# First layer's recurrence on small TensorE tiles with a new step order, and attention's scaling on GpSimd

## The chip, the cores and the metric

The kernel runs on one core of a Trainium2 chip (trn2). The metric is the time of one execution in device microseconds. Three runs of the kernel before are shown with their median; one further execution was recorded by the hardware profiler.

## What is computed

The input x has 2 x 1024 rows of 256 numbers. Two blocks follow each other, each of the form x + layernorm(block(layernorm(x))). The first block (called the first layer here) is gated linear attention with 8 heads and a SwiGLU feed-forward; the second is attention with 16 heads, then a mixture of 16 experts of which each row takes 4, plus a shared one. The change is in the first layer's recurrence and in the softmax of the second block's attention:

```
def step(S, inp):                       # one chunk of 64 rows; per head, keys of 16, values of 32
    qc, kc, vc, gc = inp
    b = cumsum(gc, axis=-2)
    qe = qc * exp(b)
    A = einsum('bhik,bhjk->bhij', qe, kc * exp(-b)) * mask
    o = einsum('bhck,bhkv->bhcv', qe, S) + einsum('bhij,bhjv->bhiv', A, vc)
    S = exp(bl)[..., None] * S + einsum('bhck,bhcv->bhkv', kc * exp(bl - b), vc)

scores = where(causal, einsum('bqnd,bknd->bnqk', q, k) * scale, -1e9)
p = softmax(scores, axis=-1)
attn = einsum('bnqk,bknd->bqnd', p, v)
```

Everything is float32. Most products are made of three products of split operands (a high and a low part), in `product3`.

## The kernel before

Three functions run one behind the other, each in a block of its own that all engines enter and leave together: `gla_layer`, `attention_layer` and `experts`.

**`gla_layer`** works in eight units of 256 rows: unit u holds 128 rows of two tiles, in four chunks of 64 for the recurrence. The 128 partitions of q, k and the gates hold 8 heads of 16 keys. Every unit goes through the same steps, each named and given to one engine. Four tables (`TENSOR_AT`, `SCALAR_AT`, `VECTOR_AT`, `GPSIMD_AT`) give every step a place, `START` gives every unit an offset, and `ORDER` sorts all steps of all units of an engine by the sum. So each engine has one fixed order, and several units are in work at a time. A step waits on the step counters of the engines that it depends on (`after`). `BANK` gives each PSUM result one of eight banks, and `EMPTIED` names the steps that must have read the bank's last content.

The steps that matter here, for a unit: `xi` (L352) transposes the input, `inbn`, `inag`, `ine`, `inr`, `innb` make its statistics (`inr` is a power -0.5 on GpSimd, L277), `xcp` copies it to `x`, `inh0/1` normalise it, `hT` transposes it, `hhi` and `hlo` split it. `z`, `q`, `k`, `v`, `gate` are its projections. From `z` come the logs of the decays and their sum `cum`, then `eb`, `enb` (exponentials), `qe` = q times eb, `ke`, `kd` (L597, `ke` times the chunk's last eb). `kdT` transposes kd, `kdc` copies it. Then:

- `dS` (L389): keys by values of each chunk, four products of 64 rows, 128 stationary and 256 moving columns. All 8 x 8 head pairs are computed; `dsm0/1` (VectorE) keep the 8 blocks that belong together with the mask `bmask`, 128 x 512 each.
- `S0` to `S3` (L600): the state after each chunk, 128 x 256.
- `qbd0` to `qbd3` (GpSimd, L296): qe of a chunk repeated for 8 heads and masked with `hmask`, 128 x 512 each.
- `A0`, `A1` (L397): two products each with 128 rows, 64 stationary columns (ke of a chunk) and 512 moving columns (qbd); `atm0/1` mask them with the triangle `tri`.
- `o` (L407, L411): for every chunk and half of the heads, one product of the state before the chunk (128 x 128 stationary) with qe, and four of v with atm (64 rows, 32 stationary columns) that add to it.
- `osq0/1`, `osum`, `lno`, `ro`, `rosg`, `og0/1`: the norm and gate of o; `oghi`, `oglo`, `wo`; then the feed-forward with `h2T`, `gu0` to `gu5`, `dn0` to `dn5`, and the layer's end with `nxT`, `nyT`.

A float32 product leaves two records in the trace. At the start GpSimd makes 28 constants one by one; TensorE waits for all of them ahead of `xi` and VectorE ahead of its first step. ACT splits the layer's weights in four parts, ahead of `hhi` (part 0), `kdc` (1, 2) and `osq0` (3), VectorE their low parts ahead of `hlo`, `dsm0` and `rosg`. `x` has four buffers; a unit's buffer comes free when the sync engine's store of it has landed.

**`attention_layer`** loops over eight pairs of heads; a turn has 32 steps of 128 queries (2 batches x 2 heads x 8, t = 0 to 7), with 128 (t + 1) keys. Step s on its engines: `score` (TensorE), `mask` (L1192) and `max` (VectorE), `exp` (ScalarE, which also sums), `inv` (L1208, reciprocal) and `norm` (L1213, scaling of the probabilities, in place) on VectorE, `turn` (L1079, transposes on TensorE), `turnhi` and `turnlo` (split), and `pv`. The places in the table `WHEN` order the steps of three engines over the 32 steps, shifted against each other; GpSimd has no part in it. `qk`, `v` and `oproj` are the projections, through one PSUM bank `J` with the splits `qkhi`, `qklo` (L1179, L1181). Turns 1 to 6 run in a hardware loop, the first and the last are written out.

Of the kernel before, what the change touches and what calls it, by code (L numbers as in the profile page):

```python
# [77 lines left out]
def gla_layer(nc, ctx, sb, sem, psum, keep, dram):  # L78
# [6 lines left out]
    with st:  # L85
# [3 lines left out]
        def gsem(name):  # L89
# [12 lines left out]
        hblk, tri, hmask, bmask = tb("ghblk", [P, P]), tb("gtri", [P, 64]), tb("ghmask", [P, 8]), tb("gbmask", [P, 8, 32])  # L102
        notfirst = tb("gnotfirst", [P, W])
        xf, x, xa = ([tb(f"g_{n}{k}", [P, 2, D]) for k in range(r)] for n, r in (("xf", 2), ("x", 4), ("xa", 3)))
# [5 lines left out]
        qbd, atm, dsm = tb("g_qbd", [P, 4, 8, 64]), tb("g_atm", [P, 2, 8, 64]), tb("g_dsm", [P, 2, 2, D])  # L110
        S = [tb(f"g_S{k}", [P, 4, D]) for k in range(4)]
# [8 lines left out]
        s_x, s_x1 = [gsem(f"x_loaded{k}") for k in range(2)], [gsem(f"x1_stored{k}") for k in range(4)]  # L120
        s_small, s_win = gsem("small_weights_loaded"), [gsem(f"weights_loaded{k}") for k in range(4)]
        s_const, s_cols, s_z = gsem("constants"), gsem("columns"), gsem("gate_weights")
        s_whi, s_wlo = gsem("weights_hi"), gsem("weights_lo")
        CONSTS = 28
        x1_rows = dram["x1"].rearrange("p c n -> p (c n)").rearrange("p (t n) -> p t n", n=D)

        TENSOR_AT = {"xi": 0, "hT": 13.7, "z": 21.4, "q": 23.08, "k": 24.64, "v": 27.35, "gate": 28.46, "kdT": 34.77, "dS":
# [3 lines left out]
        SCALAR_AT = {"xcp": 5.26, "inh0": 11.2, "inh1": 16.19, "hhi": 20.25, "abs": 27.21, "e": 28.89, "ln": 29.82, "eb":  # L131
# [76 lines left out]
        def _(sp):  # L208
# [5 lines left out]
            def store_x1(u):  # L214
                after(sp, (u, "x1"))
                sp.dma_start(x1_rows[:, 2 * u:2 * u + 2, :], x[u % 4][:]).then_inc(s_x1[u % 4], 16)
# [27 lines left out]
            for k in range(4):  # L244
                sp.wait_ge(s_x1[k], 16 * 2)
# [1819 lines left out]
```

## Time and profile before

| | us |
|---|---|
| median of 3 runs (lowest, highest) | 1661.25 (1658.25, 1664.02) |
| profiled execution, its own time | 1655.7 |
| its span in the trace | 1653.9 |
| mean granted TensorE clock, share of full | 0.955 |
| TensorE busy (matmul) | 1534.4 (93%) |
| VectorE busy | 1166.0 (70%) |
| ScalarE busy | 859.1 (52%) |
| GpSimd busy | 250.2 (15%) |

PE stands for TensorE's matmuls, PEld for its weight loads, DVE for VectorE, ACT for ScalarE, POOL for GpSimd, SP for the sync engine. Matmuls are pipelined, so the times of single ones overlap; a share of busy time is of a stretch in which several kinds of work lie. In a row of the timeline the first number is the start in us, the second the length; "x8" says how many instructions are merged in it. In a row of the groups, "busy us, mean ns of one" is followed by the idle time ahead of them and what ended it. A wait names who waited, for whom, the total in us, how often, and the longest.

### The profile page before, as it was taken

What the parts mean: (1) busy time and instruction counts of PE and PEld (TensorE: products, weight loads), DVE (VectorE), ACT (ScalarE), POOL (GpSimd) and SP (SyncE); (2) the same over time, 40 slices, a digit from 0 to 9 for tenths busy, and PEclk for the clock granted to TensorE, in tenths of its full rate; (3) what the DMA queues carried; (4) which work ended last, traced back from release to release, by engine and by line L of the source; (5) the groups of instructions that cost most, each with busy time, mean ns of one, the idle gap of its engine ahead of it and who ended that gap; (6) DMA issues with size and microseconds to landing.
All of it is one profiled execution on the core that took longest, in us unless ns stands there. A gap on an engine that the chain in (4) does not pass through costs nothing. (4 is left out here: it accounts for less than half of the span.)

```text
span 1653.9 us, 28746 instructions
## 1 busy us (share of the span) xinstructions
PE 1534.4 (93%) x9213; PEld 1289.3 (78%) x9213; DVE 1166.0 (70%) x2643; ACT 859.1 (52%) x2007; POOL 250.2 (15%) x296
## 2 busy tenths in 40 slices
PE   5899999689999999999999999999997787999988
PEld 3798898578888888888888888788886665777767
DVE  5466666489889788788888788888886677222225
ACT  4567776455555555565555555555553410355434
POOL 3232222000000000000000000000000301777760
PEclk8799899799999999999999999999999698999998
DMA  3000000100000000000000000000000471333336
GB/s 104 8 14 14 21 8 8 38 7 14 8 7 20 2 7 20 1 7 19 1 9 17 1 13 13 1 13 13 1 1 1 137 154 63 98 102 104 104 106 235
DMA packets 47817, 62.61 MB, mean 38 GB/s; under 512 B 13360, under 2 KB 34560, under 8 KB 47552
## 3 DMA queue, kind: packets, MB, share of 16 engines
q1 hardware_dynamic: 40096, 40.36, 8.0%
q0 software_dynamic: 7584, 20.72, 4.1%
q8 instruction: 50, 0.82, 0.2%
q14 instruction: 87, 0.71, 0.1%
HBM read 44.41 MB, written 16.65 MB: 37 GB/s over the span
## 5 line engine op out<-in xcount | busy, mean ns | idle before, releaser
L1155 ACT ACTIVATE a_pthi<-psum 128x512 fp32r<-128x512 f32 (+3 forms) x384 | 174.3, 490 | 82.7 <-PE psum L1079 76.6
L1148 ACT ACTIVATE a_prob<-psum,a_nmx 128x256 f32<-128x256 f32 (+6 forms) x224 | 177.7, 793 | 54.6 <-DVE a_nmx L1197 18.0
L1204 DVE TENSOR_TENSOR a_ptlo<-psum,a_pthi 128x512 fp32r<-128x512 f32 (+3 forms) x384 | 197.5, 548 | 4.1 <-ACT a_pthi L1155 1.7
L1197 DVE TENSOR_REDUCE a_nmx<-psum 128x1 f32<-128x128 f32 (+7 forms) x256 | 194.0, 758 | 8.7
L1079 PE MATMUL psum<-ident,a_prob 128*128 128x128 f32 x1120 | 161.4, 275 | 9.1 <-DVE a_ptlo L1204 6.9
L1079 PEld LDWEIGHTS psum<-ident,a_prob 128*128 128x128 f32 x1120 | 131.5, 141 | 31.0 <-DVE a_ptlo L1204 11.1
L1393 POOL MEMSET r_ones<- 128x128 f32 x1 | 0.2, 205 | 982.5 <-POOLq L774 982.5
L67 PE MATMUL psum<-a_qkhi 128*128 128x512 f32 (+4 forms) x384 | 140.8, 367 | 1.9 <-ACT a_probfirst L1148 0.7
L1132 ACT ACTIVATE a_qkhi<-psum 128x512 fp32r<-128x512 f32 x128 | 76.7, 599 | 123.1 <-PE psum L69 121.1
L67 PE MATMUL psum<-a_pthi,a_vhi 128*128 128x512 f32 (+3 forms) x384 | 132.9, 346 | 2.0 <-DVEq L968 1.4
L69 PE MATMUL psum<-a_pthi,a_vlo 128*128 128x512 f32 (+3 forms) x384 | 133.2, 347 | 0.0
L68 PE MATMUL psum<-a_ptlo,a_vhi 128*128 128x512 f32 (+3 forms) x384 | 132.6, 345 | 0.0
L69 PE MATMUL psum<-a_qkhi,a_qklo 128*128 128x512 f32 (+4 forms) x384 | 131.4, 342 | 0.0
L68 PE MATMUL psum<-a_qklo,a_qkhi 128*128 128x512 f32 (+4 forms) x384 | 131.2, 342 | 0.0
L1213 DVE TENSOR_SCALAR a_prob<-a_prob,a_inv 128x256 f32<-128x256 f32 (+6 forms) x224 | 124.0, 553 | 8.0
L1925 DVE TENSOR_TENSOR e_ac<-psum,e_sr 128x176 f32<-128x176 f32 x79 | 27.0, 341 | 145.2 <-ACT e_sr L1690 145.2
L1571 PE MATMUL psum<-e_wr,e_xT 128*128 x316 | 108.7, 467 | 1.3 <-ACT e_xT L1683 0.9
L1158 ACT ACTIVATE a_ohi<-psum 128x512 fp32r<-128x512 f32 x64 | 38.4, 600 | 113.5 <-PE psum L69 113.4
L1424 POOL DMA_INDIRECT e_xg<-x_rows,r_toki x79 | 76.8, 972 | 103.3 <-DVE r_toki L1876 79.5
L1192 DVE TENSOR_TENSOR psum<-psum,cmask 128x128 f32<-128x128 f32 x256 | 75.0, 293 | 16.8 <-PE psum L69 13.2
L1432 POOL DMA_INDIRECT picked_rows<-e_og,r_desti x79 | 78.2, 990 | 28.9 <-issue 19.2
L67 PEld LDWEIGHTS psum<-a_qkhi 128*128 128x128 f32 x384 | 72.9, 190 | 11.8 <-ACT a_probfirst L1148 0.9
(337 smaller groups left out, 4086.2 us busy)
## 6 DMA issues: line engine op xcount, KB each, us to landing
e_wr<-picked_rows SPq DMA_DIRECT2D x16, 512.0 KB, 9.6
e_wr<-in_moe_w SPq DMA_DIRECT2D x8, 512.0 KB, 5.9
g_xf<-in_xT SPq DMA_DIRECT2D x8, 256.0 KB, 3.4
x<-g_x SPq DMA_DIRECT2D x8, 256.0 KB, 2.1
aw_in<-in_aw_v SPq DMA_DIRECT2D x8, 256.0 KB, 2.7
aw_in<-in_aw_o SPq DMA_DIRECT2D x8, 256.0 KB, 2.7
x_rows<-e_x2t SPq DMA_DIRECT2D x8, 256.0 KB, 2.1
e_wr<-in_moe_w SPq DMA_DIRECT2D x2, 1024.0 KB, 8.8
```

The source lines that it names most:

```text
L67: nc.tensor.matmul(out, w[0], x[0], start=first, stop=False)
L68: nc.tensor.matmul(out, w[0], x[1], start=False, stop=False)
L69: return nc.tensor.matmul(out, w[1], x[0], start=False, stop=last)
L1079: last = nc.tensor.transpose(T[n % 2][:, (k % 4) * P:(k % 4) * P + P], probs(s)[:, k * P:k * P + P], ident[:])
L1148: return nc.scalar.activation(probs(s)[:, 0:keys], scores(s), ACT.Exp, bias=nmx[:, s % 8:s % 8 + 1], accum_out=tot[:, s % 8:s % 8 + 1])
L1155: return nc.scalar.activation(to, of, ACT.Copy)
L1197: return nc.vector.tensor_reduce(nmx[:, s % 8:s % 8 + 1], scores(s), AX_X, ALU.max, negate=True)
L1204: return nc.vector.tensor_tensor(to, of, hi.bitcast(F32), ALU.subtract)
L1213: return nc.vector.tensor_scalar(x, x, inv[:, s % 8:s % 8 + 1], None, ALU.mult)
L1424: nc.gpsimd.indirect_dma_start(out=xg[j % XG][:], out_offset=None, in_=rows, in_offset=bass.IndirectOffsetOnAxis(ap=tok_i[:, j:j + 1], axi ...
L1432: nc.gpsimd.indirect_dma_start(out=picked, out_offset=bass.IndirectOffsetOnAxis(ap=dest_i[:, j:j + 1], axis=0), in_=og[j % 4][:], in_offse ...
L1571: last = nc.tensor.matmul(bank(2 + j % 2, 0, GU), xT[j % 2][:, c * P:c * P + P], wr[:, bass.ds(expert[j], 1), c * GU:c * GU + GU].rearrang ...
```

## The change

`gla_layer`, the recurrence:

- The eight blocks of a product that belong together are no longer cut out of a full one. Partitions are taken in four groups of 32, that is two heads each. `dS` is 16 products per unit on tiles of 64 rows and 32 columns with 64 moving columns; `dsm` masks 128 x 128 per instruction, with `pairs`, a mask of two columns that says which of a group's two heads a partition belongs to. The states `S` have 64 columns instead of 256.
- One instruction `qbd` on GpSimd (128 x 512: four chunks, two heads, 64) takes the place of four.
- `A` is one step of 16 products on tiles of 32 rows and 64 columns, 128 moving columns, into four banks `A0` to `A3` (one per group of rows); `atm0/1` read across these.
- `o` first makes all products with the state, 16 on tiles of 32 rows and 64 columns, in two halves with a wait of TensorE for itself (`s_half`) between them, then all 32 products with v.
- The tables of all four engines, `START` and `BANK` are new. In steady order TensorE now has `kdT`, `h2T`, `dS`, `A`, `nxT`, `gu0`, `hT`, `gu1`, `o`, `gu2`, `osum`, where before it had `kdT`, `xi`, `dn5`, `dS`, `h2T`, `A0`, `nxT`, `A1`, `nyT`, `gu0`, `o`, `gu1`, `osum`. VectorE makes `ke`, `kd`, `qe` instead of `qe`, `ke`, `kd`.
- The constants are 25; the identity comes first and is all that TensorE waits for ahead of its first steps; VectorE waits for the constants ahead of `cum`, TensorE ahead of `osum`. Thirteen of the constants are made behind GpSimd's first step. ACT's weight part 0 is ahead of `xcp` instead of `hhi`.
- `x` has eight buffers, one per unit.

`attention_layer`: `norm` leaves VectorE's plan for a plan of GpSimd, at the same places, as a tensor_tensor product with the reciprocal broadcast.

```diff
-        xf, x, xa = ([tb(f"g_{n}{k}", [P, 2, D]) for k in range(r)] for n, r in (("xf", 2), ("x", 4), ("xa", 3)))
+        xf, x, xa = ([tb(f"g_{n}{k}", [P, 2, D]) for k in range(r)] for n, r in (("xf", 2), ("x", NU), ("xa", 3)))
-        S = [tb(f"g_S{k}", [P, 4, D]) for k in range(4)]
+        S = [tb(f"g_S{k}", [P, 4, 64]) for k in range(4)]
-        FREE = 4
-        WEIGHTS_HI, WEIGHTS_LO = {"hhi": (0,), "kdc": (1, 2), "osq0": (3,)}, {"hlo": (0,), "dsm0": (1, 2), "rosg": (3,)}
+        BANK = {"XI": 4, "HT": 0, "Z": 1, "QK": 5, "V": 6, "G": 1, "KDT": 7, "DS0": 7, "DS1": 0, "OS": 7, "W": 6, "H2": 2,
+            "GU0": 2, "GU1": 1, "GU2": 2, "GU3": 0, "GU4": 7, "GU5": 2, "DN": 3, "NX": 7, "NY": 0, "O0": 5, "O1": 6, "A0": 3,
+            "A1": 4, "A2": 5, "A3": 6}
+        FREE = 2
+        WEIGHTS_HI, WEIGHTS_LO = {"xcp": (0,), "kdc": (1, 2), "osq0": (3,)}, {"hlo": (0,), "dsm0": (1, 2), "rosg": (3,)}
...
                 if n == "dS":
                     after(pe, (u, "kdc", "vcp"), *emptied("DS0", u), *emptied("DS1", u))
-                    for r in range(2):
-                        for p in range(2):
-                            last = nc.tensor.matmul(bank(f"DS{r}", p * D, p * D + D), kdT[64 * r:64 * r + 64, p, :],
-                                                    v[64 * r:64 * r + 64, p, :], start=True, stop=True)
+                    for p in range(2):
+                        for r in range(2):
+                            for g in range(4):
+                                last = nc.tensor.matmul(psum[32 * g:32 * g + 32, BANK[f"DS{r}"], p * 64:p * 64 + 64],
+                                                        kdT[64 * r:64 * r + 64, p, 32 * g:32 * g + 32],
+                                                        v[64 * r:64 * r + 64, p, 64 * g:64 * g + 64], start=True, stop=True)
...
+                if n == "A":
+                    after(pe, (u, "qbd", "ke"), *emptied("A0", u), *emptied("A1", u), *emptied("A2", u), *emptied("A3", u))
+                    for p in range(2):
+                        for r in range(2):
+                            for g in range(4):
+                                c, rows = 2 * p + r, slice(32 * g, 32 * g + 32)
+                                last = nc.tensor.matmul(psum[64 * r:64 * r + 64, BANK[f"A{g}"], p * P:p * P + P],
+                                                        ke[rows, c * 64:c * 64 + 64], qbd[rows, c], start=True, stop=True)
...
+                    for half in range(2):
+                        for c in range(4):
+                            p, r = c // 2, c % 2
+                            a, before_c = half * P + p * 64, S[u % 4][:, c - 1] if c else S[(u - 2) % 4][:, 3]
+                            for g in (2 * half, 2 * half + 1):
+                                rows, to = slice(32 * g, 32 * g + 32), 64 * (g % 2)
+                                last = nc.tensor.matmul(psum[to:to + 64, BANK[f"O{r}"], a:a + 64], before_c[rows, :],
+                                                        qe[rows, c * 64:c * 64 + 64], start=half == 0 and p == 0, stop=False,
+                                                        skip_group_check=True)
+                        if half == 0:
+                            last.then_inc(s_half, 1)
+                            pe.wait_ge(s_half, u + 1)
+                    for p in range(2):
+                        for half in range(2):
+                            for r in range(2):
+                                a = half * P + p * 64
+                                for g in range(4):
+                                    hd = 4 * half + g
+                                    last = nc.tensor.matmul(psum[32 * g:32 * g + 32, BANK[f"O{r}"], a:a + 64],
+                                                            v[64 * r:64 * r + 64, p, hd * 32:hd * 32 + 32],
+                                                            atm[64 * r:64 * r + 64, p, hd, :], start=False, stop=True,
+                                                            skip_group_check=True)
...
-                after(pool, (u, "qe"), (u - 1, f"A{c // 2}"))
-                return nc.gpsimd.tensor_tensor(qbd[:, c], qe[:, c * 64:c * 64 + 64].unsqueeze(1).broadcast_to([P, 8, 64]),
-                                               hmask[:].unsqueeze(2).broadcast_to([P, 8, 64]), ALU.mult)
+                after(pool, (u, "qe"), (u - 1, "A"))
+                return nc.gpsimd.tensor_tensor(qbd[:], qe[:].rearrange("p (c i) -> p c i", c=4).unsqueeze(2).broadcast_to([P, 4, 2, 64]),
+                                               pairs[:].unsqueeze(1).unsqueeze(3).broadcast_to([P, 4, 2, 64]), ALU.mult)
...
-            for w in ("inv", "norm"):
-                put("dve", "norm", s, (w, s), 0)
+            put("dve", "norm", s, ("inv", s), 0)
+            put("pool", "norm", s, ("norm", s), 0)
...
-                    return nc.vector.tensor_scalar(x, x, inv[:, s % 8:s % 8 + 1], None, ALU.mult)
...
+        @block.gpsimd
+        def _(pool):
+            def work(name, i):
+                s = name[1]
+                pool.wait_ge(dve_s, at(DV, ("inv", s), i, name))
+                x = probs(s)[:, 0:(s % 8 + 1) * P]
+                by = inv[:, s % 8:s % 8 + 1].broadcast_to([P, (s % 8 + 1) * P])
+                return nc.gpsimd.tensor_tensor(x, x, by, ALU.mult)
+
+            everywhere(pool, pool_s, pool_plan, PO, work)
```

## Rows read from the trace of the kernel before

**Rows 1.** Windows of the span: busy us per engine (instructions), granted clock, DMA.

```profile
core 0: us, PE busy (x) PEld busy (x) DVE busy (x) ACT busy (x) POOL busy (x), PEclk, DMA share, GB/s
0.00:37.80 37.80, 17.34 (x79) 11.72 (x79) 18.53 (x34) 15.62 (x24) 13.03 (x39) 0.92 0.35 113
37.80:261.20 223.40, 217.79 (x1874) 188.40 (x1874) 144.29 (x377) 149.63 (x311) 61.82 (x66) 0.90 0.04 12
261.20:314.40 53.20, 36.12 (x330) 33.04 (x329) 27.96 (x85) 32.13 (x70) 6.03 (x7) 0.87 0.09 30
...
400.00:1200.00 800.00, 781.47 (x4531) 673.77 (x4529) 685.63 (x1486) 440.37 (x998) 0.00 (x0) 0.99 0.03 9
```

**Rows 2.** Windows again: two periods of the first layer, from o to o.

```profile
98.50:130.70 32.20, 32.20 (x286) 28.29 (x286) 21.87 (x61) 21.95 (x48) 9.13 (x10) 0.95 0.06 18
195.40:228.50 33.10, 33.10 (x287) 29.08 (x285) 22.33 (x61) 23.50 (x50) 9.13 (x10) 0.90 0.03 9
```

**Rows 3.** Windows again: two stretches at the lower clock, first and last of six.

```profile
72.40:75.80 3.40, 3.40 (x14) 3.04 (x13) 0.42 (x1) 2.15 (x5) 0.02 (x1) 0.51 0.00 0
...
232.80:236.20 3.40, 3.40 (x23) 3.11 (x23) 1.70 (x5) 1.60 (x4) 0.58 (x2) 0.50 0.00 0
```

**Rows 4.** Timeline of PE at the start of o of unit 1.

```profile
98.50 0.41 PE L407 MATMUL psum<-g_qe,g_S 128*128 128x64 f32 x2 [0.34 <-DVE g_atm L597]
98.83 0.32 PE L411 MATMUL psum<-g_atm,g_v 64*32 64x64 f32 x8
99.08 0.43 PE L407 MATMUL psum<-g_qe,g_S 128*128 128x64 f32 x2
```

**Rows 5.** Timeline of PE: A of unit 1, dS of unit 2 and the next step.

```profile
94.54 1.94 PE L397 MATMUL psum<-g_qbd,g_ke 128*64 128x512 f32 x8
...
124.50 1.14 PE L389 MATMUL psum<-g_v,g_kdT 64*128 64x256 f32 x8
125.58 0.66 PE L326 MATMUL psum<-ident,g_h 128*128 128x128 f32 x4
```

**Rows 6.** Groups of POOL from 66.9 to 261.2 us: the masking products.

```profile
L296 POOL TENSOR_TENSOR g_qbd<-g_qe,ghmask 128x512 f32<-128x512 f32 x24 | 26.5, 1134 | 1.0 <-DVE g_qe L600 1.0
```

**Rows 7.** Groups of DVE, the same stretch; the last row of the whole span.

```profile
L600 DVE SCALAR_TENSOR_TENSOR g_S<-g_S,g_eb,g_dsm 128x256 f32<-128x256 f32 x24 | 11.4, 474 | 0.0
L597 DVE TENSOR_TENSOR g_dsm<-psum,gbmask 128x512 f32<-128x512 f32 x12 | 7.8, 686 | 4.2 <-PE psum L389 4.2
...
L1192 DVE TENSOR_TENSOR psum<-psum,cmask 128x128 f32<-128x128 f32 x256 | 75.0, 293 | 16.8 <-PE psum L69 13.2
```

**Rows 8.** Groups of DVE from 66.9 to 261.2 us: products of two SBUF inputs.

```profile
L597 DVE TENSOR_TENSOR g_kd<-g_ke,g_eb 128x256 f32<-128x256 f32 x6 | 5.7, 950 | 0.8
...
L597 DVE TENSOR_TENSOR g_lb<-g_lb,g_la 128x256 f32<-128x256 f32 x6 | 2.6, 426 | 4.5 <-ACT g_la L516 4.5
```

**Rows 9.** Timeline of the head: PE, ACT and DVE.

```profile
6.04 1.22 PE L342 MATMUL psum<-gw_up,gw_lowT 16*128 16x128 f32 x4 [0.46 <-ACT gw_lowT L469]
...
8.84 1.12 PE L352 MATMUL psum<-ident,g_xf 128*128 128x128 f32 x4 [1.58 <-POOL cmask L313]
...
13.83 0.93 ACT L469 ACTIVATE gw_hi<-gw_in,gcols 128x768 fp32r<-128x768 f32 x1
...
18.52 0.68 DVE L597 TENSOR_TENSOR g_hlo<-psum,g_hhi 128x512 fp32r<-128x512 f32 x1
```

**Rows 10.** Attention, 400 to 1200 us: a wait, a group, and one step's timeline.

```profile
PE psum L67 <- DVE a_qklo L1179: 12.4, 5, 2.6
...
L1213 DVE TENSOR_SCALAR a_prob<-a_prob,a_inv 128x768 f32<-128x768 f32 (+6 forms) x189 | 104.6, 553 | 6.7
...
440.30 0.15 DVE L1208 RECIPROCAL a_inv<-a_tot 128x1 f32<-128x1 f32 x1
440.49 0.75 DVE L1213 TENSOR_SCALAR a_prob<-a_prob,a_inv 128x1024 f32<-128x1024 f32 x1
...
444.49 1.03 PE L1079 MATMUL psum<-ident,a_prob 128*128 128x128 f32 x8
```

More of the change, by code:

```diff
@@ L119, in gla_layer @@
         pe_s, act_s, dve_s, pool_s = (gsem(n + "_steps") for n in ("tensor", "scalar", "vector", "gpsimd"))
-        s_x, s_x1 = [gsem(f"x_loaded{k}") for k in range(2)], [gsem(f"x1_stored{k}") for k in range(4)]
+        s_x, s_x1 = [gsem(f"x_loaded{k}") for k in range(2)], gsem("x1_stored")
         s_small, s_win = gsem("small_weights_loaded"), [gsem(f"weights_loaded{k}") for k in range(4)]
-        s_const, s_cols, s_z = gsem("constants"), gsem("columns"), gsem("gate_weights")
+        s_const, s_cols, s_z, s_half = gsem("constants"), gsem("columns"), gsem("gate_weights"), gsem("states_half")
@@ L243, in _ @@
                     load_x(u + 5)
-            for k in range(4):
-                sp.wait_ge(s_x1[k], 16 * 2)
+            sp.wait_ge(s_x1, 16 * NU)
         @block.gpsimd
@@ L314, in others @@
                                              fill=MASKED, base=0, pattern=[[-1, P]], channel_multiplier=1))
-            others()
+            for k, (n, u) in enumerate(ORDER["pool"]):
+                if k == 1:
+                    others()
+                work(n, u).then_inc(pool_s, 1)
             assert step[0] == CONSTS, step[0]
-            for n, u in ORDER["pool"]:
-                work(n, u).then_inc(pool_s, 1)
         @block.tensor
@@ L334, in gate_weights @@
             def gate_weights():
[L335 removed]
+                pe.wait_ge(s_const, IDENT)
                 pe.wait_ge(s_small, 3 * 16)
@@ L401, in work @@
                     after(pe, (u, "atm1", "atm0", "S2", "vcp"), (u - 2, "S3"), *emptied("O0", u), *emptied("O1", u))
-                    for c in range(4):
-                        p, r = c // 2, c % 2
-                        before_c = S[u % 4][:, c - 1] if c else S[(u - 2) % 4][:, 3]
-                        for half in range(2):
-                            a = half * P + p * 64
-                            nc.tensor.matmul(bank(f"O{r}", a, a + 64), before_c[:, half * P:half * P + P],
-                                             qe[:, c * 64:c * 64 + 64], start=True, stop=False, skip_group_check=True)
-                            for g in range(4):
-                                hd = 4 * half + g
-                                last = nc.tensor.matmul(psum[32 * g:32 * g + 32, BANK[f"O{r}"], a:a + 64],
-                                                        v[64 * r:64 * r + 64, p, hd * 32:hd * 32 + 32],
-                                                        atm[64 * r:64 * r + 64, p, hd, :], start=False, stop=True,
-                                                        skip_group_check=True)
+                    for half in range(2):
[10 more added lines that the diff above has]
+                            pe.wait_ge(s_half, u + 1)
@@ L695, in work @@
                     after(dve, (u, "dS"), (u - 1, ("S2", "S3")[r]))
-                    bm = bmask[:].rearrange("p a b -> p (a b)").unsqueeze(1).broadcast_to([P, 2, D])
-                    return tt(dsm[:, r], halves(bank(f"DS{r}")), bm, ALU.mult)
+                    of = bank(f"DS{r}", 0, P).rearrange("p (a j n) -> p a j n", a=2, j=2)
+                    return tt(dsm[:, r].rearrange("p a (j n) -> p a j n", j=2), of,
+                              pairs[:].unsqueeze(1).unsqueeze(3).broadcast_to([P, 2, 2, 32]), ALU.mult)
                 if n[0] == "S":
```

119 lines of the change are left out of this document (54 added, 65 removed), and 24 rows, old and new, of tables (SCALAR_AT, TENSOR_AT, VECTOR_AT).

## Prediction, made before the changed kernel was run

> **What bounds the kernel now.** The windows of the span give four stretches [rows 1]. Up to 37.8 us the first unit fills the pipeline and TensorE (PE) is busy for 17.3 us only. From 37.8 to 261.2 us (first matmul of step o in unit 0 to that of unit 7: seven periods of 31.9 us) PE is busy for 217.8 of 223.4 us. From 261.2 to 314.4 us the last unit drains. From 400 to 1200 us, the steady part of attention, PE is busy for 781.5 of 800 us and VectorE (DVE) for 685.6. Then two single periods of the first layer [rows 2]: PE has no gap, ScalarE (ACT) is busy for 22.0 of 32.2 and 23.5 of 33.1 us, DVE for 21.9 and 22.3. So PE's own work sets the pace in both layers: work taken off PE counts one for one until ACT is next, and work taken off DVE counts only where PE waits for DVE.
>
> PE also runs at half clock now and then: the middle row of [rows 1] has a mean granted clock of 0.90. Six stretches between 72.4 and 236.2 us, 27.3 us together, are at the lower level (1.2 GHz; the row prints 0.5); the first and the last are in [rows 3]. Each starts inside or right after an o, when PE has run several us of small products. They cost half their length, 13.7 us.
>
> **PE's part of the recurrence.** In o of unit 1 a state product (L407, two records) starts 0.33 us before the four products with v that follow it (L411, eight records), and these 0.25 us before the next state product [rows 4]. Eight rounds of some 0.61 us make 4.9 us. Step A takes 1.94 us for four matmuls of 512 columns, two beside each other on halves of the array's columns; dS takes 1.08 us (124.50 to 125.58) for four of 256 [rows 5]. Together 7.9 us of each unit.
>
> To price the new tiles I take from A: 1.94 us for two rounds of two passes over 512 columns is 0.95 ns per column and pass. A matmul of 64 columns then streams 0.12 us and one of 128 columns 0.24 us; the round of 0.25 us holds 0.12 of streaming and 0.13 of fixed cost around a change of tile form. That tiles on different rows run beside each other is in the dS row: in turn its four would stream 1.95 us, and they take 1.08.
> - dS: 16 matmuls of 64 columns on tiles of 64 x 32, eight side by side, two rounds: 2 x 0.12 + 0.13 = 0.37; with 64 instructions to issue I take 0.5. Bounds: 0.37, and four rounds at 0.25 = 1.0.
> - A: 16 of 128 columns on 32 x 64, eight side by side: 2 x 0.24 + 0.13 = 0.62. Bound above, four side by side: 4 x 0.24 + 0.13 = 1.1.
> - o, state part: 16 of 64 columns, two side by side: 8 x 0.12 + 2 x 0.13 = 1.23. PE also waits once for itself between the halves; behind that wait stand the second half and the v part, and for those ACT's osq. No row has such a wait of PE: below it costs nothing, above one round of 0.25; I take 0.2, near the round. Bound above, one tile at a time: 16 x 0.12 + 0.26 + 0.25 = 2.4.
> - o, v part: 32 matmuls without a change of form between them: 4 x 0.12 + 0.13 = 0.61 with eight side by side, 2.0 as now; I take 0.9.
>
> Sum 0.5 + 0.62 + 1.43 + 0.9 = 3.45 us, so **4.45 us less per unit**; by the bounds between 7.9 - 2.8 = 5.1 and 7.9 - 6.5 = 1.4.
>
> In the state part two tiles on different rows write one PSUM bank at a time, which no row of before has. The Trainium skill, page TensorEngine Tiling (Array Packing), section Gotcha 1: PSUM Pressure, says that different row tiles cannot access the same bank simultaneously. By it this part would be 16 x 0.12 + 0.26 = 2.2 us, and the kernel 8 x 1.0 = 8 us slower than forecast, 1632. The sum keeps 1.23, since dS shows row tiles side by side; the bound of 2.4 covers the other case.
>
> **DVE and Pool in the first layer.** Pool's four masking products, 1134 ns each [rows 6], become one of the same 512 elements: 3.4 us less between qe and A. Two dsm go from 686 ns to a 128-element product (as the mask, 293 ns), 0.8 us less; four S go from 474 ns to 64 elements, between 0.29 and the 0.15 of a reciprocal; I take 0.24, 0.9 us less [rows 7, 10]. kd takes 950 ns where a plain product of its size takes 426 [rows 8]: it runs while Pool masks. It now comes before qe, so before the masking: 0.5 us less. In the steady part all of that is beside PE's dense gu and dn products of other units and is costed at nothing there; if that cover goes, these terms are its price, on the side of a gain.
>
> **The new order.** ACT's work stays at 22 to 23.5 us per unit. PE's period would fall to 31.9 - 4.45 = 27.4 us, so ACT must work for 80 to 86% of it behind in-order waits; and between kdT and dS now stands h2T alone instead of xi and dn5, so ACT's kdc must fit behind it. I take 1 us of new waits per period, 7 in all (bounds 0 and 3 per period). o shrinks from 4.9 to 2.3 us, so I expect half of the slow clock's 13.7 us back, 6.8 (bounds 0 and 13.7). The eight buffers of x take away ACT's wait for stores, which ends no gap of PE; SP issues the same transfers in the same order.
>
> **The head.** PE's first transposes start at 8.84, behind the last constant, though its gate products end at 7.26; now they wait only for the identity: 1.5 us. ACT's first weight split (from 13.83) moves ahead of xcp, beside the statistics, and with it DVE's low part, which keeps hlo until 18.52 [rows 9]: some 2.5 us more, if the four loads have landed by then. The constants that go behind the first rsqrt on Pool delay xn, which is not due before xa. With the shorter dsm, S and kd, o of unit 0 starts 5 us earlier. Bounds 2 and 7.
>
> **Attention.** Each scaling moves from DVE (0.75 us for 1024 elements) to Pool. Pool's price by [rows 6] is 1134 / 512 = 2.2 ns per element: 2.27 us for 1024, and 40.8 us per pair of heads, of some 118 (189 scalings of the 28 longer ones per pair fall in 800 us). A Pool instruction waits for its reciprocal, and behind it stands only the next scaling. The chain has room: the reciprocal ends at 440.45, the transposes start at 444.49 [rows 10], 4.04 us against 2.27. So PE waits for nothing new. Nor does it gain: of the 18.5 us that PE is idle in 800, 12.4 are five waits for a_qklo, once per turn of the loop, not for a scaling. In the drain of the last pair, where steps stand alone, the longer scaling costs up to 1.5 us; I take +1 for the layer (bounds -3 and +5). What DVE could lose: a product with two SBUF inputs is held by Pool (kd, [rows 8]); in the loop only the four weight splits per pair are of that kind, at most 2.3 us each, in DVE's idle 14%.
>
> **Sum**, against the profiled execution (span 1653.9, its own time 1655.7, some 5.6 below the median of 1661.25): 7 x -4.45 = -31.2; clock -6.8; waits +7; head -5; o in the drain -2.5; attention +1: -37.5. Profile about 1618, median **1624**. With all terms at their good ends -35.7 - 13.7 - 7 - 3 - 3 = -62; at their bad ends 7 x (3 - 1.4) - 2 + 5 = +14.
>
> **Rivals.** (a) *ACT and DVE take over.* PE's work falls, but their in-order waits hold the period at some 30.5: 7 x -1.4 - 5 - 2.5 + 1 = -16, **1645**. For it: ACT at 86% of 27.4. Against: ACT still has 10 us free in each period [rows 2]. (b) *The tiles take turns*, slower than before: place, dS, A and the state part, 48 matmuls a unit. One after the other they stream 16 x 0.24 + 32 x 0.12 = 7.7 us, with 2.0 for v and 0.2 for the wait 9.9, 2.0 more than now; with 0.13 of fixed cost each 16.1, 8.2 more. In between, 8 x 5 = +40 less the head: **1696**. It decides from (7.9 - 2.2) / 48 = 0.12 us per matmul. Against: [rows 5], where tiles on rows and on columns both overlap; for: not both at once, and not at 32 rows. (c) *It cancels*: savings at the lower bound, 7 x 1.4, and the head are eaten by 2 us of waits per period: **1661**.
>
> **Numbers.** Forecast (-50 to -22) 0.60, (a) 0.24, (c) 0.06, (b) 0.10. A measurement of this kernel can tell some 0.3% (5 us) from no change. Faster 0.84, same 0.06, slower 0.10. The range takes in (a) and the good ends short of all at once, 1602 to 1652; the forecast's own is 1611 to 1640.
>
> **What would show it.** Right: periods between the o's of 27 to 28 us, o near 2.3, A near 0.6, PE still without gaps, fewer stretches at 0.5 behind o, attention's 800 us with PE as busy as now, DVE near 72% (685.6 - 104.6 us of scaling) and Pool near 34%. Wrong: A or the state part over 2 us; PE idle behind kdc, atm or ACT; transposes that wait for Pool's scaling.

## The result, and the profile after

The median is **1596.87 us** (1596.47 to 1598.60, 4 runs) against 1659.75 us (1655.62 to 1664.02, 4 runs) for the kernel before: a ratio of 0.9616, interval 0.9593 to 0.9639, 62.9 us less. The forecast was 1624 with a range of 1602 to 1652: the direction was right, the gain 1.7 times as large, and the time lies 5 us below the range. The profiled execution has a span of 1594.6 us, 59.3 less than before.

Windows of the changed kernel, cut as in [rows 1] and [rows 2] (first matmul of o of unit 0, of unit 7, first product of attention; then four periods from unit 2 to 6, then 800 us of attention's steady part):

```profile
core 0: us, PE busy (x) PEld busy (x) DVE busy (x) ACT busy (x) POOL busy (x), PEclk, DMA share, GB/s
0.00:32.10 32.10, 15.35 (x132) 12.62 (x132) 16.29 (x43) 17.82 (x29) 9.92 (x34) 0.92 0.42 134
32.10:212.70 180.60, 174.03 (x2326) 165.25 (x2327) 124.29 (x373) 146.07 (x308) 35.97 (x45) 0.97 0.05 15
81.85:187.00 105.15, 103.22 (x1391) 98.59 (x1390) 77.10 (x240) 90.22 (x194) 22.68 (x28) 1.00 0.06 20
212.70:263.40 50.70, 34.13 (x338) 31.07 (x337) 26.59 (x81) 31.66 (x69) 5.15 (x6) 0.85 0.10 32
349.00:1149.00 800.00, 787.50 (x4603) 681.02 (x4602) 590.37 (x1283) 446.80 (x1012) 255.53 (x219) 1.00 0.03 9
```

| stretch | before, us | after, us | difference | forecast |
|---|---|---|---|---|
| head, to o of unit 0 | 37.8 | 32.1 | -5.7 | -5 |
| seven periods | 223.4 | 180.6 | -42.8 | -31.0 (-31.2 - 6.8 + 7) |
| drain, to attention's first product | 53.2 | 50.7 | -2.5 | -2.5 |
| attention, to its last product with the probabilities (1277.0, 1216.6) | 962.6 | 953.2 | -9.4 | +1 |
| the rest | 376.9 | 378.0 | +1.1 | 0 |

Two stretches carry the miss: the periods of the first layer (11.8 us more than forecast) and attention (10.4 more). The granted clock of the four periods is 1.00 where [rows 2] had 0.95 and 0.90: no half-clock stretch is left between 47.4 and 248.7 us.

TensorE in unit 3 of the changed kernel, to set against [rows 4] and [rows 5] (which, counted from the o at 37.8 us as unit 0, show o and A of unit 2 and dS of unit 3): dS, A and the transposes behind it, then o's state part (L407) and v part (L419) and the product behind it.

```profile
102.51 0.46 PE L386 MATMUL psum<-g_v,g_kdT 64*32 64x64 f32 x32
102.90 0.69 PE L396 MATMUL psum<-g_qbd,g_ke 32*64 32x128 f32 x32
103.97 0.66 PE L322 MATMUL psum<-ident,g_hx 128*128 128x128 f32 x4 [0.38 <-ACT g_hx L583]
...
107.82 1.43 PE L407 MATMUL psum<-g_qe,g_S 32*64 32x64 f32 x32
109.18 0.86 PE L419 MATMUL psum<-g_atm,g_v 64*32 64x64 f32 x64
109.97 0.39 PE L67 MATMUL psum<-g_h2hi,gw_hi 128*128 128x256 f32 x1
```

By the starts, dS takes 0.39 us, A 0.69, the state part 1.36 and the v part 0.79: 3.23 in all, where 3.45 was forecast. Behind A, TensorE waits 0.38 us for ACT's hx.

Groups of GpSimd and of VectorE from 56.0 to 212.7 us, answering [rows 6], [rows 7] and [rows 8]:

```profile
L292 POOL TENSOR_TENSOR g_qbd<-g_qe,gpairs 128x512 f32<-128x512 f32 x6 | 6.2, 1042 | 14.1 <-DVE g_qe L607 14.1
...
L607 DVE SCALAR_TENSOR_TENSOR g_S<-g_S,g_eb,g_dsm 128x64 f32<-128x64 f32 x24 | 7.2, 302 | 0.2
L604 DVE TENSOR_TENSOR g_dsm<-psum,gpairs 128x128 f32<-128x128 f32 x12 | 3.2, 266 | 0.0
L604 DVE TENSOR_TENSOR g_kd<-g_ke,g_eb 128x256 f32<-128x256 f32 x6 | 2.6, 426 | 6.7 <-ACT g_eb L526 6.7
```

dsm costs a little less than forecast (266 ns for 293) and S a little more (302 for 240), and kd, now ahead of the masking, takes the 426 ns of a plain product instead of 950.

**Where attention's 9.4 us are.** The prediction named the five waits for a_qklo at the turns of the loop and then left them standing. One such turn, before: ACT's high part of q/k, VectorE's low part, and TensorE's next product that uses the same bank.

```profile
680.92 0.60 ACT L1132 ACTIVATE a_qkhi<-psum 128x512 fp32r<-128x512 f32 x1 [2.08 <-PE psum L69]
...
682.55 0.69 DVE L1179 SCALAR_TENSOR_TENSOR a_qklo<-psum,a_qkhi 128x512 fp32r<-128x512 f32 x1 [2.46 <-ACT a_pthi L1155]
...
683.30 0.79 PE L67 MATMUL psum<-xx_hi,aw_khi 128*128 128x512 f32 x1 [2.44 <-DVE a_qklo L1179]
```

And after:

```profile
628.84 0.60 ACT L1149 ACTIVATE a_qkhi<-psum 128x512 fp32r<-128x512 f32 x1 [2.00 <-PE psum L1096]
...
629.47 0.69 DVE L1196 SCALAR_TENSOR_TENSOR a_qklo<-psum,a_qkhi 128x512 fp32r<-128x512 f32 x1 [1.38 <-ACT a_qkhi L1149]
...
630.22 0.50 PE L67 MATMUL psum<-xx_hi,aw_khi 128*128 128x512 f32 x1 [1.35 <-DVE a_qklo L1196]
```

Before, VectorE's low part starts 1.03 us after ACT's high part has ended (681.52), although nothing else that it needs is late; after, it starts within 0.03 us. In 800 us TensorE's five waits of this kind shrink from the 12.4 us of [rows 10] to:

```profile
PE psum L67 <- DVE a_qklo L1196: 7.3, 5, 1.7
```

The view of the loop's own line (branches and register work of each engine's queue; the start times in us stand behind the durations) shows why. The first row of a turn is FUSED_REGOPS, the last COMPARE_BRANCH. Before:

```profile
L979 ACTq COMPARE_BRANCH  x1: 45/45/45, 678.3 to 678.3; - x1
...
L979 DVEq COMPARE_BRANCH  x1: 63/63/63, 679.6 to 679.6; - x1
L979 ACTq FUSED_REGOPS  x1: 59/59/59, 680.8 to 680.8; - x1
L979 DVEq FUSED_REGOPS  x1: 74/74/74, 682.4 to 682.4; - x1
```

After:

```profile
L994 ACTq COMPARE_BRANCH  x1: 45/45/45, 626.3 to 626.3; - x1
...
L994 DVEq COMPARE_BRANCH  x1: 67/67/67, 627.6 to 627.6; - x1
L994 DVEq FUSED_REGOPS  x1: 74/74/74, 627.9 to 627.9; - x1
L994 ACTq FUSED_REGOPS  x1: 59/59/59, 628.7 to 628.7; - x1
```

From the branch back to the first instruction of the next turn VectorE's queue needs 2.8 us before and 0.3 after; ACT's needs 2.4 in both. In that time the DMA queue for instructions moves code. One turn of the loop, by DMA queue (packets, MB, share), before:

```profile
q14 instruction: 10, 0.08, 0.2%
```

After:

```profile
q14 instruction: 5, 0.04, 0.1%
```

Each packet is 8192 bytes. By their times against the rows of each queue (a row is one record of the trace, register work and branches included), five per turn are ACT's in both kernels and the other five of before are VectorE's: two right behind the branch, then about one for every 128 rows. VectorE's queue has 442 rows per turn before, and 378 after, since a scaling with the register work of its wait is two rows less in each of 32 steps. So VectorE reads its whole loop from memory in every turn before, and not at all after. The half-clock stretches behind three of the five longer waits (at 683.3, 922.3 and 1041.7 us, 3.4 us each) are gone with them. So the 9.4 us have two parts of about the same size: the five waits are 5.1 us shorter, and half of the three stretches, an upper estimate of what they cost, is another 5.1.

The Trainium skill, page Runtime: NRT & Kernel Launch, section Instruction fetch mechanics, says that most engines hold 32 KiB of instructions, filled one block ahead in order, and that a branch to a target outside what is held stops the engine until the block has come. It gives the block as 16 KiB; the packets here are 8192 bytes, and four of those are 32 KiB. The runs fit four blocks held: every loop that is read again (VectorE's before and in e4, ACT's in both kernels) shows five packets per turn. That four stay is inferred from this, not seen.

### The profile page after: what moved, and what is told of

Its sections match the earlier page's. It is cut to its first block and busy times, and to the rows that moved or that the text cites. A ratio compares the mean times of both kernels' runs of the same rounds, so it can differ in the third digit from the quotient of the medians.

```text
span 1594.6 us, 29988 instructions
## 1 busy us (share of the span) xinstructions
PE 1485.8 (93%) x9725; PEld 1266.7 (79%) x9725; DVE 1020.2 (64%) x2388; ACT 856.4 (54%) x2007; POOL 517.8 (32%) x525
## 5 line engine op out<-in xcount | busy, mean ns | idle before, releaser
L1245 POOL TENSOR_TENSOR a_prob<-a_prob,a_inv 128x256 f32<-128x256 f32 (+6 forms) x224 | 284.5, 1284 | 495.8 <-DVE a_inv L1225 486.9
L1229 DVE TENSOR_TENSOR a_olo<-psum,a_ohi 128x512 fp32r<-128x512 f32 x64 | 43.6, 682 | 98.3 <-ACT a_ohi L1175 94.7
L271 POOL TENSOR_TENSOR g_scl<-g_scl,g_expo 128x4 f32<-128x4 f32 (+1 forms) x32 | 27.9, 872 | 176.6 <-DVE g_scl L638 176.6
```

What stands on the lines that cost most here:

```text
L1245: return nc.gpsimd.tensor_tensor(x, x, by, ALU.mult)
```

## The experiments

The medians of the kernel before differ a little from one group of runs to the next (1661.74 us beside e1 to e4, 1658.14 beside e5 to e8, 1659.51 beside e9 and e10); each ratio is to the median beside it. The diffs are cut to the lines that matter, with the cuts marked.

**Attention's part undone, e1.** The changed kernel with `attention_layer` of before.

```diff
...
-            put("dve", "norm", s, ("inv", s), 0)
-            put("pool", "norm", s, ("norm", s), 0)
+            for w in ("inv", "norm"):
+                put("dve", "norm", s, (w, s), 0)
...
```

> The changed kernel with attention's scaling back on VectorE (the first layer stays new). The trace of the changed kernel has attention 9.4 us shorter (953.2 against 962.6 us from its first product to the last turn's end); of five turns of the loop each lost one wait of TensorE from 2.9 to 1.85 us, and three half-clock stretches went. Theory C (code): at the loop's back edge VectorE reads its program again from memory when the loop's body does not fit (442 rows of its queue per turn before, 2.8 us from the branch to the next row; 378 rows and 0.28 us after). Then this kernel has 442 rows again, 2.8 us at each edge, and takes 1606 us (1603 to 1609). Theory L (load): VectorE, 86% busy, runs late, and a lighter queue is earlier; then also 1603 to 1609, but with the branch at 0.3 us and VectorE late by queued work. Theory N (neither: attention gained from another start or clock): 1597 to 1600.

1606.66 us (1604.11 to 1612.62), ratio 0.9661 (0.9623 to 0.9700). Five turns, TensorE's waits:

```profile
PE psum L67 <- DVE a_qklo L1191: 13.1, 5, 2.7
```

VectorE's queue has 442 rows per turn, ten packets and 2.9 to 3.1 us at the branch again. Attention's part is worth 9.8 us (1606.66 less 1596.87), and theory C holds over L by the branch; the next runs part them further.

**Attention's part alone, e2.** The kernel before with the changed `attention_layer`; the diff is that of e1, reversed.

> The kernel before with attention's scaling on GpSimd alone (the first layer stays old). VectorE's loop body has 378 rows as in the changed kernel, but begins at another place of its program. Theory C, where only the length of the body counts: 1650 us (1647 to 1653), branch to next row 0.3 us. Theory B (blocks: code comes in blocks of 8192 bytes, one about every 128 rows, one block is read ahead, four stay; a body that touches four and reads ahead a fifth is read again in every turn, so its place counts too): 378 rows lie in three blocks only if they begin within 6 rows of a block's start; here they most likely do not, the branch takes 2.8 us again and the time is 1657 to 1661. Theory L (load): 1650 with no change at the branch.

1650.94 us (1647.21 to 1656.48, 10 runs), ratio 0.9940 (0.9920 to 0.9959): 10.8 us less. VectorE's branch takes 0.3 us, and the five waits are short:

```profile
PE psum L67 <- DVE a_qklo L1184: 7.0, 5, 1.6
```

The guess under theory B, that the code would lie badly here, was wrong: VectorE's branch is row 1336 of its queue, two rows from its place in the changed kernel (1338). So this run doesn't part C from B.

**The place of the code, e4.** Waits that are always met, ahead of VectorE's steps in attention:

```diff
-            everywhere(dve, dve_s, dve_plan, DV, work)
+            [dve.wait_ge(s_win["v"], 16) for _ in range(64)]; everywhere(dve, dve_s, dve_plan, DV, work)
```

> The changed kernel with 64 waits that are always met ahead of VectorE's attention steps; nothing else. Its loop body keeps 378 rows and its work. Theory B (blocks): the body now lies in four blocks, a fifth is read ahead, and it is read again in every turn: 2.8 us at the branch, TensorE's waits at the edges back from 1.85 to 2.9 us, 1603 to 1609. Theory C (length alone): 0.3 us at the branch and 1596 to 1598. Theory L (load): 1596 to 1598, as VectorE has no more work.

1610.61 us (1609.43 to 1614.27), ratio 0.9694 (0.9653 to 0.9734). The loop's own line on VectorE's queue:

```profile
L994 DVEq COMPARE_BRANCH  x1: 63/63/63, 632.2 to 632.2; - x1
...
L994 DVEq FUSED_REGOPS  x1: 74/74/74, 635.0 to 635.0; - x1
```

Window of 800 us of attention:

```profile
345.00:1145.00 800.00, 782.54 (x4526) 675.89 (x4525) 583.27 (x1269) 438.95 (x997) 251.01 (x217) 0.99 0.03 10
```

TensorE's waits in it:

```profile
PE psum L67 <- DVE a_qklo L1196: 12.5, 5, 2.6
```

And the code of one turn:

```profile
q14 instruction: 10, 0.08, 0.2%
```

Same steps, same load (583 of 800 us), same 378 rows per turn, but 31 rows further on in the queue (its branch is row 1369): 2.8 us at the branch, ten packets, and 13.7 us more than the changed kernel. That is all of attention's gain and 4 us more. In the profiled run the waits are 5.2 us longer than the changed kernel's, and four half-clock stretches of 3.4 us stand in the steady part of attention, one more than in the kernel before; half of them is 6.8 us. Why the clock fell once more is open. Length alone (C) and load (L) fall as causes; where the loop lies decides with its length, as B says. By B's own count (378 rows fit three blocks of 128 only from within 6 rows of a block's start) the changed kernel's place was luck; no run here measured how wide that margin is.

**Load without length, e6.** The reciprocal goes to GpSimd and the scaling stays on VectorE:

```diff
-            put("dve", "norm", s, ("inv", s), 0)
-            put("pool", "norm", s, ("norm", s), 0)
+            put("pool", "norm", s, ("inv", s), 0)
+            put("dve", "norm", s, ("norm", s), 0)
...
+                return nc.gpsimd.tensor_tensor(inv[:, s % 8:s % 8 + 1], tot[:, s % 8:s % 8 + 1], neg[:], ALU.pow)
...
```

> The changed kernel with the two steps changed over in attention: the scaling of 128 to 1024 elements goes back to VectorE, and the reciprocal of one column goes to GpSimd (as a power of -1). VectorE's loop body keeps 378 rows at the same place of its program, but VectorE is busy for some 84% of attention as before, not 74%. Theory B (blocks of code): no reading at VectorE's branch (0.3 us), edges as in the changed kernel, 1595 to 1600. Theory L (load of VectorE): 1603 to 1609, as with the scaling on VectorE in the first experiment.

1597.82 us (1596.73 to 1599.01), ratio 0.9619 (0.9584 to 0.9655), the changed kernel's time. The window of 800 us:

```profile
345.00:1145.00 800.00, 787.64 (x4597) 680.85 (x4596) 662.78 (x1286) 446.99 (x1013) 123.93 (x220) 1.00 0.03 9
```

And TensorE's waits in it:

```profile
PE psum L67 <- DVE a_qklo L1197: 7.1, 5, 1.6
```

VectorE is busy for 663 us of 800, 80 more than in e4, and the waits are 7.1 us instead of 12.5. What the move to GpSimd bought was not VectorE's time but 64 rows of its loop: moving another step of 64 rows does as well.

**The same for ACT, e3.** ACT still reads its loop in each turn (286 rows, five blocks: the last is read 5 rows ahead of the branch). The edit of e4, ahead of ACT's steps:

```diff
-            everywhere(act, act_s, act_plan, AC, work)
+            [act.wait_ge(s_win["v"], 16) for _ in range(64)]; everywhere(act, act_s, act_plan, AC, work)
```

> The changed kernel with 64 waits that are always met ahead of ScalarE's attention steps, so that its loop's code lies 64 instructions further on; nothing else. ScalarE's body has 286 rows; in the trace its queue reads five blocks of 8192 bytes per turn, the last of them 5 rows ahead of the back edge, and 2.4 us pass from the branch to the next new row. Theory B (blocks): 64 further the body ends inside its third block, touches four with the one ahead, and is not read again: the branch takes 0.3 us, TensorE's wait of 1.85 us at each edge shrinks to under 0.5, and the time falls by 6 to 10 us, to 1587 to 1591. Theory C (length alone): 286 rows as ever, 2.4 us at the edge, 1596 to 1598.

1587.58 us (1585.89 to 1592.99), ratio 0.9563 (0.9522 to 0.9603): 9.3 us less than the changed kernel, and the fastest of all that ran. ACT's branch:

```profile
L994 ACTq COMPARE_BRANCH  x1: 45/45/45, 624.9 to 624.9; - x1
L994 ACTq FUSED_REGOPS  x1: 59/59/59, 625.2 to 625.2; - x1
```

The window of 800 us:

```profile
345.00:1145.00 800.00, 794.64 (x4651) 687.62 (x4651) 596.22 (x1297) 452.18 (x1024) 257.09 (x220) 1.00 0.03 9
```

And the timeline at the turn of the loop:

```profile
625.93 0.60 ACT L1149 ACTIVATE a_qkhi<-psum 128x512 fp32r<-128x512 f32 x1 [0.49 <-PE psum L69]
...
627.37 0.50 PE L67 MATMUL psum<-xx_hi,aw_khi 128*128 128x512 f32 x1
```

No packet of the instruction queue is left in a turn of the loop, the view of TensorE's waits is empty for these 800 us, and TensorE's busy time there rises from 787.50 to 794.64.

**ACT's waits in the kernel before, e10.** The same edit to the kernel before.

> The kernel before with 64 waits that are always met ahead of ScalarE's attention steps; nothing else. ScalarE's code is then no longer read again in each turn, VectorE's (442 rows) still is, 2.8 us at its branch. Theory M (the later of the two sets the edge: ScalarE's q/k split ends 3.1 us after its branch, VectorE's low part cannot start until 2.8 us after its own, later branch): TensorE's wait stays at 2.4 to 2.9 us, 1656 to 1661. Rival (each costs by itself, the two add up): 9 us less, as in the changed kernel, 1649 to 1653.

1665.45 us (1660.86 to 1669.55, 10 runs), ratio 1.0027 (1.0008 to 1.0046). ACT's branch takes 0.2 us, VectorE's 2.8 to 3.1, and TensorE's waits are the 12.4 us of [rows 10]:

```profile
PE psum L67 <- DVE a_qklo L1179: 12.5, 5, 2.7
```

The later engine sets the edge (theory M): ACT's gain shows only once VectorE's is taken. The time is 6 us above the kernel before and 4 us above the forecast. In the profiled run attention starts 7 us later than before (321.5 us), with one more half-clock stretch (266.8 to 273.6) in a layer whose code is the same. Why is open.

**Small tiles in the old order, e5.** The kernel before with dS, S and o on the small tiles; A, the tables, the banks and attention as they were. The edits are those of the change in `dS`, `dsm`, `S` and `o`; with the mask `bmask` three of the 28 constants go.

```diff
...
-        S = [tb(f"g_S{k}", [P, 4, D]) for k in range(4)]
+        S = [tb(f"g_S{k}", [P, 4, 64]) for k in range(4)]
...
-                    for c in range(4):
...
+                    for half in range(2):
+                        for c in range(4):
...
```

> The kernel before, with the small tiles in dS, in the states (64 columns) and in o (state part first, then v) alone: A, its masks, every table of places, the banks and all of attention stay as before. Theory W (work: TensorE's own time sets the pace, the order matters little): dS falls from 1.07 to 0.42 us and o from 4.9 to 2.3 at full clock, 3.25 us less per unit, 26 us in eight; with a shorter o the half-clock stretches behind o go too, 13.7 us: 1661 - 40 = 1621 (1617 to 1626), periods of 26.9 us. Theory O (order: the old places were made for the old durations, and the engines' waits take what the tiles give): periods of 30 us, 1642 to 1650. Theory W without the clock's part: 1635.

1621.12 us (1619.54 to 1623.35), ratio 0.9762 (0.9724 to 0.9799): 37.0 us less (theory W with the clock: 40 less, from 1661). Four periods:

```profile
112.80:225.10 112.30, 109.92 (x1295) 99.18 (x1294) 82.15 (x240) 92.69 (x197) 36.46 (x40) 1.00 0.05 16
```

These periods are 28.1 us, 0.6 of it waits (112.30 less 109.92, by four). Over all seven, from o of unit 0 (35.3 us) to that of unit 7 (225.1), a period takes 27.1 us, near W's 26.9: the first ones are shorter. No half-clock stretch stands between 50.0 and 265.0.

**o's order, e7.** The new tiles, but state and v products in turns as before:

```diff
...
+                            for g in range(4):
+                                hd = 4 * half + g
...
                         if half == 0:
                             last.then_inc(s_half, 1)
                             pe.wait_ge(s_half, u + 1)
-                    for p in range(2):
-                        for half in range(2):
-                            for r in range(2):
...
```

> The changed kernel, with o's products in the old order again: for each half and chunk two products with the state and then four with v, on the new tiles; the wait of TensorE for itself stays between the halves. Theory F (each change between the two forms of tiles costs 0.13 us): eight rounds of 0.5 us and the wait, 4.2 us for o instead of 2.3, 15 us in eight units. With theory K (a long run of such small products is what lets the clock fall) half-clock stretches come back behind most o, up to 13.7 us: 1617 to 1627. Without it 1610 to 1614. If the change of form is free, 1596 to 1599.

1624.65 us (1621.11 to 1628.67), ratio 0.9781 (0.9740 to 0.9822). TensorE at the start of o in unit 3:

```profile
120.24 0.33 PE L407 MATMUL psum<-g_qe,g_S 32*64 32x64 f32 x4
120.50 0.32 PE L412 MATMUL psum<-g_atm,g_v 64*32 64x64 f32 x8
120.75 0.33 PE L407 MATMUL psum<-g_qe,g_S 32*64 32x64 f32 x4
```

And the window of a half-clock stretch that begins inside o of unit 2:

```profile
92.10:98.90 6.80, 6.80 (x54) 5.47 (x54) 1.09 (x3) 2.63 (x5) 0.00 (x0) 0.50 0.25 81
```

Each half round, from one form of tiles to the other, takes the 0.25 us that [rows 4] showed, though by the prediction's price only 0.12 of it is columns. o takes 4.20 us at full clock, as worked out (theory F). Half-clock stretches came back in or behind four of seven o (units 1 to 7), 17.1 us together, as theory K expected; but this o is longer and changes form at each half round, and the run doesn't part the two. One thing more is in these rows: the two products of a state round lie on different rows of the array and write one bank, and they take the same 0.25 us as the four of v; in turn they would, by the same price, take 0.24 + 0.13 = 0.37.

**A longer o without changes of form, e8.**

```diff
...
-                                for g in range(4):
-                                    hd = 4 * half + g
+                                for g in range(4 * 4):
+                                    g = g % 4; hd = 4 * half + g
...
```

> The changed kernel with the four products of v in each round of o issued four times over (o's result then holds v's part four times); no change of form is added. o takes 1.46 + 4 x 0.82 = 4.7 us instead of 2.3, 20 us in eight units. Theory K (a long run of small products lets the clock fall): half-clock stretches behind o in most of units 1 to 7, as in the kernel before, 1623 to 1632. Rival (it was the old order, or the change of forms inside o): none, and 1616 to 1619.

1642.71 us (one run; before 1658.14): more than either theory. o takes 6.8 to 8.0 us in units 0 to 6 (5.7 in unit 7), not 4.7: in its midst TensorE stands still, with nothing that the profile shows to wait for ("issue"). TensorE in unit 3:

```profile
123.68 2.15 PE L419 MATMUL psum<-g_atm,g_v 64*32 64x64 f32 x171
127.47 1.91 PE L419 MATMUL psum<-g_atm,g_v 64*32 64x64 f32 x85 [1.64 <-issue]
```

And the window of a half-clock stretch that begins at the end of o of unit 4:

```profile
158.60:168.70 10.10, 9.06 (x152) 8.32 (x153) 1.86 (x6) 4.68 (x9) 0.00 (x0) 0.51 0.15 45
```

On the other DMA queue for instructions (q8) a packet of 16384 bytes is on its way from 125.1 to 126.0 us, across the start of this pause (125.83); that TensorE ran out of instructions is likely by that, and not shown. Half-clock stretches stand at the end of o in units 1, 3, 4, 5 and 6, as K says, without any change of form added, but a pause lies in these o as well. So e7 and e8 show that half-clock stretches follow an o that takes longer, and leave open what in it (the length itself, the changes of form, the pause) brings them.

**The head undone, e9.** The changed kernel with all constants first, TensorE waiting for them, and ACT's first weight part ahead of `hhi`:

```diff
-        WEIGHTS_HI, WEIGHTS_LO = {"xcp": (0,), "kdc": (1, 2), "osq0": (3,)}, {"hlo": (0,), "dsm0": (1, 2), "rosg": (3,)}
+        WEIGHTS_HI, WEIGHTS_LO = {"hhi": (0,), "kdc": (1, 2), "osq0": (3,)}, {"hlo": (0,), "dsm0": (1, 2), "rosg": (3,)}
...
-                if k == 1:
+                if k == 0:
                     others()
...
-            gate_weights()
+            gate_weights(); pe.wait_ge(s_const, CONSTS)
```

> The changed kernel with the head as before: all 25 constants ahead of GpSimd's first step, TensorE waits for all of them ahead of its first transposes of x, ScalarE's first weight split back ahead of hhi. In the kernel with the old head and the small tiles of dS, S and o the first o starts at 35.4 us, in the kernel before at 37.8, in the changed one at 32.1. Theory H (the head's waits are worth the 3.3 us between 35.4 and 32.1): 1599.5 to 1601.5, first o at 35 to 36. Rival (the new order of the steps makes the difference, the waits are hidden): at most 0.5 us, first o at 32 to 32.6.

1600.08 us (1598.43 to 1600.72, 6 runs), ratio 0.9631 (0.9606 to 0.9657): 3.2 us more than the changed kernel, first o at 34.6 us. The first transposes of x, the transposes of h, and the first product with weights:

```profile
7.26 1.11 PE L348 MATMUL psum<-ident,g_xf 128*128 128x128 f32 x4
...
12.38 1.12 PE L322 MATMUL psum<-ident,g_ht 128*128 128x128 f32 x4 [4.00 <-ACT g_ht L511]
...
17.73 0.55 PE L67 MATMUL psum<-g_hhi,gw_hi 128*128 128x256 f32 x1 [3.38 <-DVE g_hlo L604]
```

In the changed kernel the first two start at 7.28 and 12.41 us, and the third:

```profile
15.03 0.55 PE L67 MATMUL psum<-g_hhi,gw_hi 128*128 128x256 f32 x1 [0.65 <-DVE g_hlo L604]
```

So the size was right and the reason half right. The wait for the constants costs nothing here (three of the 28 of before are gone, and the last is there in time), and the 2.7 us at the first product come with ACT's weight part: `hlo` stands behind VectorE's low part of the weights, which needs ACT's high part and starts at 14.51 us here and at 11.21 in the changed kernel. That is read from the two traces; no run undid the weight part alone.

## Why the prediction was wrong, point by point

Two terms carry the miss: attention (10.4 us beyond its term) and the clock (up to 9.6 beyond its own). Without attention's miss the time would have been some 1607 us, inside the range. Attention's term had its mechanism wrong; the clock's had only its size wrong.

**Direction and bound.** Right: TensorE set the pace and still does (103.22 of 105.15 us in four periods), with ACT next at 90.22.

**TensorE's part.** Right: 7.9 to 3.23 us where 3.45 was forecast. dS 0.39 (0.5), A 0.69 (0.62), state part 1.36 (1.43), v part 0.79 (0.9). Rival (b) falls: tiles on different rows and columns run beside each other, at 32 rows too (A's 16 products would stream 16 x 0.24 = 3.8 us one after the other). By the rule of the Trainium skill's page TensorEngine Tiling (Array Packing), section Gotcha 1: PSUM Pressure, row tiles do not write one bank at once, and by the prediction's estimate the state part would take 2.2 us; the trace shows 1.36, and 0.25 per round in e7. The rule did not cost time in this kernel, where the two tiles write different partitions of the bank.

**New waits, +7.** Too high. In the four periods TensorE is idle for 1.93 us, 0.48 per period, most of it the 0.38 behind A, where [rows 2] had none. Over all seven periods its idle time grew from 5.6 us (223.40 less 217.79) to 6.6 (180.60 less 174.03), 1.0 us in all: the first periods of before had waits too. Rival (a) falls: ACT is busy for 86% of a period, as forecast, and late by 0.38 us in each.

**The clock, -6.8: mis-sized.** I expected half of six stretches back; all six went, and the long one around unit 0's o (31.4 to 55.3 us, o from 37.8), which I had not counted, shrank too (26.8 to 37.1 and 40.5 to 47.3). In the seven periods 44.8 us at half clock became 11.9, and half of the difference is 16.4 us, 9.6 more than forecast and beyond the bound of 13.7. With -32.7 for the work (7.9 less 3.23, seven times) and +1.0 of idle time that gives -48.1, where -42.8 was measured. The 5.3 us between lie in TensorE's busy time. Half the length, and so the 16.4, is too much for a half-clock stretch that lies in o: one of its rounds took 0.98 us there (134.41 to 135.39) and 0.61 at full clock. And in the four periods the products outside the recurrence take some 0.3 us more each period, by their starts. How the 5.3 us divide between the two is open. e5 and e7 show what the clock hangs on: with o at 2.15 us no stretch is left in the periods even in the old order, with o at 4.2 us four of seven come back in the new one.

**Attention, +1: the step that failed.** Its bounds were -3 and +5; it gave -9.4. GpSimd's price was near (1.90 us for 1024 elements, 2.27 forecast), no transposes wait for it in the 800 us, VectorE is busy for 74% (72% forecast). But the sentence "Nor does it gain: of the 18.5 us that PE is idle in 800, 12.4 are five waits for a_qklo, once per turn of the loop, not for a scaling" took the waits as fixed because the scaling is not among what they wait for. What they waited for was VectorE's queue, which read its loop's code again after each branch (2.8 us), and 64 rows less ended that (0.3 us). In e1 and e2 that is worth 9.8 and 10.8 us, e4 takes it back by the place of the code alone, and e6 keeps it with the scaling on VectorE. The kernel's edit did something that its diff doesn't say, and that the loop came to lie well was luck.

**Head and drain.** -5.7 and -2.5 for -5 and -2.5. Of the head 2.5 us came in e5, with the small tiles (o of unit 0 at 35.3 us): there the first transposes of x start at 7.24 us instead of 8.84, so 1.6 us are the three constants that went with `bmask`. The other 3.2 came with the new order and ACT's weight part, of which e9 gives back 2.5. So the 1.5 us for the constants were right in size and came from there being fewer of them, not from TensorE waiting for less (e9). No run tests the drain's term by itself.

## What to carry to other kernels

Where a tuned loop shows the same wait once per turn, at its branch, look at the branch rows of every engine's queue and at the instruction queue's packets before taking the wait as data: 64 rows of VectorE's loop were worth 10 us here, and 64 idle waits ahead of ACT's loop another 9, though nothing as long as VectorE was the later one (e10). A change that moves instructions from one engine to another also moves code, so its gain has to be tested against a kernel that moves the code alone. Group small products by the form of their tiles: each change of form cost some 0.13 us in o (0.25 less 0.12 of columns), and half-clock stretches followed an o of 4.2 us in four of seven units and an o of 2.15 us in none.

## What the runs showed of the hardware that was not expected

- A loop's code is read again in every turn or not at all, depending on its place: VectorE's 378 rows took 0.3 us at the branch with the branch at rows 1336 and 1338 of the queue, and 2.8 to 3.0 us at row 1369; ACT's 286 rows took 2.4 us at row 1094 and 0.3 us at row 1125.
- 64 waits that are met at once show as 31 more rows in a queue (VectorE's in e4, ACT's in e3 and e10).
- In a long run of products of 64 columns on tiles of 64 rows and 32 columns TensorE paused without a wait that the profile shows: 171 records in 2.15 us, then 1.64 us without one (e8, unit 3).
